# A vision block on eight cores: unread transposes before the normalised rows, other orders of the attention's steps, a split last sum

## What was changed

There are six parts. (1) While the rows are normalised, TensorE makes 34 transposes of the unit matrix into a bank that nobody reads. (2) The eight copies of the sums go through their elements in another order. (3) The lists of stages of TensorE (odd steps), ScalarE and VectorE (even steps) are put in other orders. (4) The splits of weights hang on other stages: of the four pieces of a group the second, third and fourth are split sooner on VectorE, GpSimd's subtractions (`aside`) come one step sooner, and the splits and early matmuls of the output projection are spread otherwise. (5) GpSimd adds the bias to the second tile only once the expert weights of the first are applied (`lw_ready`); `positive` waits only for values above zero, so the first tile's addition stays right behind its normalisation. (6) The last tile's low-rank sum for its first half is drawn before the second half of the last base product, and the last half of the final sum is made and stored in two pieces.

```diff
+IDLE_PRODUCTS = 34
-WO_TAIL = {(-1, "t"): [(0, 0, 0)], (0, "kvB"): [(0, 0, 1), (0, 1, 0)], (0, "t"): [(0, 1, 1)], (0, "s"): [(0, 2, 0), (0, 2, 1)], (0, "v"): [(0, 3, 0)], (1, "qa"): [(0, 3, 1)], (1, "pt"): [(1, 0, 0), (1, 0, 1)]}
+WO_TAIL = {(-1, "qc"): [(0, 0, 0)], (-1, "s"): [(0, 0, 1)], (0, "kvB"): [(0, 1, 0)], (0, "t"): [(0, 1, 1)], (0, "pt"): [(0, 2, 0)], (1, "qa"): [(0, 2, 1)], (1, "qc"): [(0, 3, 0)], (1, "t"): [(0, 3, 1), (1, 0, 0)], (1, "v"): [(1, 0, 1)]}
...
     def copy(act, q, i):
-        a(m.hT.rearrange("p a (c j) -> p j c a", c=SEQS)[:, js], pH(q, i), ACT.Copy).then_inc(m.h_copied, 1)
+        a(m.hT.rearrange("p a (c j) -> p a c j", c=SEQS)[:, :, :, js], pH(q, i).rearrange("p j c a -> p a c j"), ACT.Copy).then_inc(m.h_copied, 1)
...
+    def idle_products(pe):
+        for _ in range(IDLE_PRODUCTS):
+            nc.tensor.transpose(m.bank[2][:, 0:P], m.ident[:], m.ident[:])
...
     # TensorE, the odd steps
-            [("qa", 0), ("q5", 0), ("q6", 0), ("qc", 0), ("t", 1), ("pt", 2), ("kvA", None), ("kvR", None), ("v", 2), ("s", 1)],
+            [("qa", 0), ("q5", 0), ("q6", 0), ("kvA", None), ("qc", 0), ("t", 1), ("pt", 2), ("kvR", None), ("v", 2), ("s", 1)],
     # ScalarE, the even steps
-        run([("kvc", None), ("kg", None), ("ke", None), ("tc", 1), ("qe", 0), ("d", None), ("se", 1), ("o", 2)],
+        run([("kvc", None), ("kg", None), ("tc", 1), ("ke", None), ("d", None), ("qe", 0), ("se", 1), ("o", 2)],
     # VectorE, the even steps
-        run([("kr", None), ("ptm", 2), ("tl", 1), ("qm", 0), ("sm", 1), ("qr", 0), ("kd", None), ("qd", 0), ("sp", 1)],
+        run([("kr", None), ("tl", 1), ("ptm", 2), ("qm", 0), ("kd", None), ("sm", 1), ("qr", 0), ("qd", 0), ("sp", 1)],
...
-    def base(pe, t, y):
+    def base(pe, t, y, chunks=range(KC)):
-        for c in range(KC):
+        for c in chunks:
-    def lora(pe, t):
+    def lora(pe, t, ys=(0, 1)):
-        for y in range(2):
+        for y in ys:
...
     def add_bias(pool, t):
         pool.wait_ge(xn_ready, t + 1)
+        positive(pool, lw_ready, t)
...
+    PARTS_OUT = [(t, y, slice(y * HALF, (y + 1) * HALF)) for t in range(TILES) for y in range(2)]
+    t_last, y_last, span = PARTS_OUT.pop()
+    PARTS_OUT += [(t_last, y_last, slice(a, a + HALF // 2)) for a in range(span.start, span.stop, HALF // 2)]
     # finish and store go by PARTS_OUT: one sum and one store for each part
...
-            for at, pieces in (((n - 1, "o"), w[:1]), ((n, "kvc"), w[1:2]), ((n, "d"), w[2:3]), ((n, "o"), w[3:]), ((n, "o"), aux),):
+            for at, pieces in (((n - 1, "o"), w[:1]), ((n - 1, "o"), w[1:2]), ((n, "kvc"), w[2:3]), ((n, "qe"), w[3:]), ((n, "o"), aux),):
                 highs.setdefault(at, []).extend(pieces)
-            for at, pieces in (((n - 1, "qd"), w[:1]), ((n, "kr"), w[1:2]), ((n, "sp"), w[2:3]), ((n, "sp"), w[3:]),):
+            for at, pieces in (((n - 1, "qd"), w[:1]), ((n - 1, "sp"), w[1:2]), ((n, "qm"), w[2:3]), ((n, "qr"), w[3:]),):
                 lows.setdefault(at, []).extend(pieces)
-            aside += [(at, k) for at, pieces in ((n + 2, aux),) for k in pieces]
+            aside += [(at, k) for at, pieces in ((n + 1, aux),) for k in pieces]
-        wo_highs = {(STEPS - 2, "kg"): [0], (STEPS - 2, "qe"): [1], (STEPS - 1, "qe"): [2], (STEPS, "kg"): [3], (STEPS, "tc"): [4], (STEPS, "o"): [5]}
-        wo_lows = {(STEPS - 2, "qm"): [0], (STEPS - 2, "qd"): [1], (STEPS, "kr"): [2], (STEPS, "qm"): [3], (STEPS, "sp"): [4], (STEPS + 2, "kr"): [5]}
+        wo_highs = {(STEPS - 2, "kvc"): [0], (STEPS - 2, "kg"): [1], (STEPS - 2, "se"): [2], (STEPS - 1, "qe"): [3], (STEPS, "ke"): [4], (STEPS, "o"): [5]}
+        wo_lows = {(STEPS - 2, "kr"): [0], (STEPS - 2, "qr"): [1], (STEPS - 1, "qm"): [2], (STEPS, "kd"): [3], (STEPS, "qr"): [4], (STEPS + 1, "tl"): [5]}
...
             norm["rows"](pe)
+            norm["idle_products"](pe)
             norm["transposes"](pe)
...
-            out["base"](pe, 1, 1)
-            out["lora"](pe, 1)
+            out["base"](pe, 1, 1, range(KC // 2))
+            out["lora"](pe, 1, (0,))
+            out["base"](pe, 1, 1, range(KC // 2, KC))
+            out["lora"](pe, 1, (1,))
```

More of the change, by code:

```diff
@@ L499, in low @@
             nc.vector.tensor_tensor(columns(m.xl, t, j), features(t, j), columns(m.xh, t, j), ALU.subtract).then_inc(x_lo, 1)
-    return dict(rows=rows, keep=keep, moments=moments, variances=variances, root=root,
+    return dict(rows=rows, idle_products=idle_products, keep=keep, moments=moments, variances=variances, root=root,
                 normalise=normalise, normalise_act=normalise_act, transposes=transposes,
@@ L1200, in lw_low @@
         v.tensor_tensor(lwl[:, t, :], LWT[:, 0:P], lwh[:, t, :], ALU.subtract).then_inc(lw_lo, 1)
+    PARTS_OUT = [(t, y, slice(y * HALF, (y + 1) * HALF)) for t in range(TILES) for y in range(2)]
+    t_last, y_last, span = PARTS_OUT.pop()
+    PARTS_OUT += [(t_last, y_last, slice(a, a + HALF // 2)) for a in range(span.start, span.stop, HALF // 2)]
     def finish(dve, t):
         dve.wait_ge(hb_ready, t + 1)
[L1204 to L1207, removed]
+        for tt, y, at in PARTS_OUT:
+            if tt == t:
+                dve.wait_ge(f_done, 2 * t + y + 1)
+                hs = m.ht[:, t, at]
+                v.tensor_tensor(hs, F[t][y][:, at.start - y * HALF:at.stop - y * HALF], hs, ALU.add).then_inc(fin_ready, 1)
     def store(eng, t):
-        for y in range(2):
-            eng.wait_ge(fin_ready, 2 * t + y + 1)
-            eng.dma_start(io["out"][t * P:(t + 1) * P, cols(y)], m.ht[:, t, cols(y)]).then_inc(out_done, 16)
+        for i, (tt, _, at) in enumerate(PARTS_OUT):
+            if tt == t:
+                eng.wait_ge(fin_ready, i + 1)
+                eng.dma_start(io["out"][t * P:(t + 1) * P, at], m.ht[:, t, at]).then_inc(out_done, 16)
     def stored(eng):
-        eng.wait_ge(out_done, 16 * 2 * TILES)
+        eng.wait_ge(out_done, 16 * len(PARTS_OUT))
     return dict(project=project, x_transpose=x_transpose, gates=gates, base=base, lw_transpose=lw_transpose, lora=lora,
```

## The computation

```python
h = tok(A_abslog, A_phase, x, 1024)           # a kernel of 1024 steps for each sequence and position
h = h + attn(layernorm(h), Wq, Wk, Wv, Wo)    # 32 query heads, 8 key/value heads, 128 wide
h = h + ffn(layernorm(h), gate_w, base_w, base_b, lora_A, lora_B)

# tok:  A = exp(A_abslog + 1j*A_phase); K[c,h,l] = 2*Re sum_n C[c,h,n]*(A-1)/log(A) * A**l
# attn: q, k, v = x @ Wq, x @ Wk, x @ Wv;  g = log_sigmoid(k) / 16
#       o = 0.5 * window_softmax(rope(q), rope(k), v) + 0.5 * gla_scan(softmax(q), softmax(k), v, g)
#       return bf16(o) @ Wo
# ffn:  logits = x @ gate_w.T; the best 2 of 8 experts, softmax of their logits as weights w
#       return x @ base_w.T + base_b + 2 * sum_e w_e * (x @ lora_A[e].T) @ lora_B[e].T
```

## Baseline

| | us |
|---|---|
| median of the runs | 326.44 |
| lowest of the runs | 325.55 |
| the profiled execution, its own time | 327.73 |
| span of its slowest core (core 3) | 325.8 |
| spans of all its cores | 319.7 to 325.8 |
| busy: PE, DVE, ACT, POOL | 283.4, 257.8, 211.1, 48.0 |

### Its profile

How to read it: one execution, slowest core, us unless ns; L and a number is a source line. 1 busy time by engine, 2 the same in 40 slices (tenths; PEclk the granted TensorE clock), 3 DMA queues, 4 the chain that set the end, 5 groups by cost and what they waited for, 6 DMA issues and landing times.

```text
span 325.8 us, 5849 instructions; the slowest of 8 cores (319.7 to 325.8 us)
## 1 busy us (share of the span) xinstructions
PE 283.4 (87%) x2030; PEld 169.9 (52%) x2030; DVE 257.8 (79%) x491; ACT 211.1 (65%) x551; POOL 48.0 (15%) x41
## 2 busy tenths in 40 slices
PE   0066499899999799899999899998799999999895
PEld 0065484564764664765755655754444434445452
DVE  6999688998998798898898798969985587459241
ACT  6986645387987787888879779586965465312100
POOL 8477000000005005005013013000000000022000
PEclk9999779999999999999999999999999999999999
DMA  7999969945422943943935910544268997000011
GB/s 74 214 236 204 222 208 249 320 107 177 116 81 75 257 184 87 264 170 113 275 129 147 318 58 0 203 186 140 121 256 239 314 317 294 0 0 2 0 66 65
DMA packets 11405, 52.85 MB, mean 162 GB/s; under 512 B 1648, under 2 KB 2288, under 8 KB 9328
## 3 DMA queue, kind: packets, MB, share of 16 engines
q1 hardware_dynamic: 10080, 49.29, 48.7%
q0 software_dynamic: 1152, 3.15, 6.8%
q10 hardware_dynamic: 144, 0.04, 0.1%
HBM read 54.57 MB, written 1.05 MB: 171 GB/s over the span
## 4 chain that ended last, share of the span: by engine, by line
PE 48%; DVE 29%; issue 11%; ACT 7%; DMA 4%; DVEq 0%; SPq 0%; ACTq 0%
PE bank L1060 9%; PE bank L713 7%; PE bank L715 7%; PE bank L714 7%; DVE group L634 4%; DVE group L570 4%; DMA work<-in_wo 4%; ACT work L852 2%; DVE work L949 2%; PE bank L835 2%; DVE work L935 2%; PE bank L1096 2%; PE bank L1094 2%; PE bank L1095 2%; PE bank L816 1%
## 5 line engine op out<-in xcount | busy, mean ns | idle before, releaser
L713 PE MATMUL bank<-group,x_high 128*128 128x512 f16 (+1 forms) x248 | 81.4, 328 | 0.1
L714 PE MATMUL bank<-group,x_high 128*128 128x512 bf16 (+1 forms) x248 | 81.2, 328 | 0.0
L715 PE MATMUL bank<-group,x_low 128*128 128x512 f16 (+1 forms) x248 | 81.2, 328 | 0.0
L1060 PE MATMUL bank<-group,oT 128*128 128x512 f16 (+1 forms) x256 | 56.8, 379 | 1.3 <-DVE group L634 0.7
L570 DVE TENSOR_TENSOR group<-stage,group 128x1536 bf16<-128x1536 f32 x28 | 48.5, 1751 | 0.0
L1060 PEld LDWEIGHTS bank<-group,oT 128*128 128x128 bf16 x256 | 24.7, 98 | 31.4 <-issue 2.2
L852 ACT ACTIVATE work<-bank,work 128x128 f32<-128x128 f32 x64 | 22.7, 375 | 22.6 <-issue 16.5
L548 ACT ACTIVATE group<-stage 128x1536 f16<-128x1536 f32 x24 | 36.6, 1527 | 0.0
L634 DVE TENSOR_TENSOR group<-stage,group 128x2048 bf16<-128x2048 f32 x12 | 27.4, 2287 | 8.4 <-ACT group L629 8.4
L713 PEld LDWEIGHTS bank<-group,x_high 128*128 128x128 f16 x248 | 24.2, 98 | 18.6 <-issue 5.3
L715 PEld LDWEIGHTS bank<-group,x_low 128*128 128x128 f16 x248 | 24.3, 98 | 16.5
(11 more groups left out here) (191 smaller groups left out, 528.2 us busy)
## 6 DMA issues: line engine op xcount, KB each, us to landing
stage<-in_wqkv SPq DMA_DIRECT2D x32, 768.0 KB, 10.0
stage<-in_wo SPq DMA_DIRECT2D x12, 1024.0 KB, 7.3
stage<-in_base SPq DMA_DIRECT2D x8, 512.0 KB, 5.0
work<-in_wo SPq DMA_DIRECT2D x4, 1024.0 KB, 14.5
group<-in_wqkv POOLq DMA_DIRECT2D x8, 384.0 KB, 20.7
out_rows<-h_rows SPq DMA_DIRECT2D x4, 256.0 KB, 2.3
stage<-in_ag SPq DMA_DIRECT2D x1, 544.0 KB, 5.4
bias<-in_base_b SPq DMA_DIRECT2D x1, 512.0 KB, 32.5
```

Of the source, the lines that this page charges most:

```text
L713: mm(out, xh[:, c, tok], wv[0], start=(c == 0), stop=False, skip_group_check=True)
L714: mm(out, xh[:, c, tok], wv[1], start=False, stop=False, skip_group_check=True)
L715: last = mm(out, xl[:, c, tok], wv[0], start=False, stop=(c == KC - 1), skip_group_check=True)
L1060: last = nc.tensor.matmul(Y[t][y][:], m.oT[:, t, head, :], w, start=(head == 0 and part == 0), stop=(head == HEADS - 1 and part == 1))
```

## A guess before measuring

Behind the opening stage TensorE was taken to bound the kernel; 1.6 + 0.2 + 3 + 1 + 0.2 = 6 us took 326.4 to 320.4 us. It predicted 320.6 us, between 315.5 and 325.5.

## Measured

The kernel now needs 2.5% less time.

The kernel after takes 317.85 us (317.75 to 317.98), against 325.74 us before (325.55 to 326.44): a ratio of 0.9753, with a 95% interval of 0.9734 to 0.9772. That is about 8 us less. The profiled execution took 317.75 us, and its cores' spans lie between 314.9 and 315.9 us, where those of before lay between 319.7 and 325.8 us. The metric is the slowest core, so a part of the gain is that no core falls behind.

The account below looks back on a forecast made before the run.

Parts of the forecast that it names:

- the start: Before and in the first products: 34 unread transposes fill TensorE's 3.57 us idle gap and hold its clock; counted 1.6 us.
- the end: Kernel's end: putting off GpSimd's second-tile bias addition gives 1 us, splitting the last sum 0.2 us at most.
- the term for the middle: Attention: new orders and earlier subtractions remove a third of TensorE's idle time, some 10 us; counted 3 us.
- the copies: Opening stage: the other order of the eight copies gives perhaps 0.2 us.
- The way to a slower end: Attention: GpSimd's earlier subtractions hold VectorE's softmax chain once per group, for six groups; about 334 us; slower given 0.05.
- this term, counted at 1 us: Kernel's end: a small VectorE operation takes 2.24 us beside GpSimd's second-tile bias addition, which is put off; 1 us.
- The split of the last sum: Kernel's end: splitting the last sum, 0.69 us, into two halves and two stores gives 0.2 us at most.

## Afterwards

### Why the prediction was right

The prediction was 320.6 us (its terms add up to 320.4), with a range of 315.5 to 325.5; 317.85 us lies inside it. Faster by over 2% happened; it had been given 0.40, and a time within 2% had been given 0.55. The terms for the start and the end had the right mechanism and were small. That the term for the middle came near is luck, since its mechanism was not seen.

**The main cause.** The largest single part of the 8 us that a run shows is the waits of ScalarE for late pieces of the last layer's weights. In the kernel before, GpSimd frees the staging slots of these pieces late, the loads that wait for the slots come late, and ScalarE stood waiting for 0.4 us on one core and for 6.4 us on the slowest; each core lost another amount, and the slowest sets the time. That GpSimd is behind them shows in the old kernel with GpSimd's subtractions alone moved a step sooner: there no core waited for a piece, though the time rose to 332.9 us for a reason told below. With only ScalarE's copy of the second piece put off in the old kernel, these waits vanished and the time fell to 324.0 us (ratio 0.9906, interval 0.987 to 0.9941), by about 3 us. On the slowest core these waits are 4.3 of the 5.6 us by which the four heads with such pieces became shorter: they took 95.9 us, 91.6 with the copy put off, and 90.3 in the new kernel. Taking the unread transposes out of the new kernel costs 2.4 us, and putting the old end back costs 2.1 us. The three make up most of the 8 us, if parts that were measured one by one may be added.

The new kernel removes the waits by letting GpSimd work a step sooner, and this pays only together with the new list of TensorE, which starts GpSimd 1.24 us later within the step, just past VectorE's scaling of the queries. With the old list of TensorE alone put back the kernel took 355.0 us: GpSimd then met these four operations, which went from 1.14 to 4.87 us while TensorE waited 4.74 us. Not all of that is GpSimd's: with the old list and most of GpSimd's work cut, a head still took 23.7 us instead of 22.6.

**The start: counted 1.6 us, and 0.2 for the copies; the transposes measured 2.4.** The step was right: the idle time lowered the clock (0.50, the 1.2 GHz level, around 40 us) and the transposes hold it (1.00, the 2.4 GHz level, in the same stretch). The loss also differed from core to core before (the first head began at 47.9 to 49.3 us; after, at 47.1 to 47.5), which a count on one core leaves out. The copies alone were not run; a pair of them takes 0.85 us instead of 1.07 in the traces. The Trainium skill, "TensorE: Matmul & The Clock Gate", section "Part 4: PE-mode transpose", says that the full clock does not engage for transposes. This trace does not bear it out for a clock that is already full: through a stretch of 36 to 40 us that held nothing but transposes the granted clock was 1.00. Whether transposes alone would raise it, no run here shows.

**The middle: counted 3 us, a third of TensorE's idle time.** The reason given for the third, that engines in strict order trade one wait for another, named no wait. The wait that mattered, worth about 3 us by the run above, is ScalarE's for late pieces, and the prediction had looked at TensorE's idle time alone; that the loss differs from core to core (0.4 to 6.4 us) stood in the cores' spans. What else the middle gave nearly cancels on the slowest core: the first head became 1.5 us longer, with the new places of the splits, and the last one 1.9 us shorter, nearly all of it by the new list of TensorE (21.2 us with the old list put back, 19.4 with the new).

**The way to a slower end, 334 us, was real.** The prediction named it: GpSimd's earlier subtractions hold up VectorE once per group of weights. It counted six holds of 2.24 us, where the trace has five pairs of subtractions, and added them to the whole forecast, not to the gains of the start alone, as it says. With that one line changed alone in the old kernel the time was 332.9 us. With the new places of the splits as well it was 358.1 us, and 334.8 us when most of GpSimd's work was cut out of that kernel with its order left, so that 23 of those us are contention. The change escapes it by TensorE's list, which the prediction had counted only as one of several orders. The Trainium skill, "GPSIMD Engine Reference", section "1. Specifications", states that GpSimd shares its SBUF interfaces with VectorE and that they contend when a VectorE instruction has two SBUF inputs. The traces agree: beside GpSimd, operations with an input from PSUM keep their 0.68 us, and with the old list of TensorE put back, of the four scalings, which have two SBUF inputs, the two that started behind a subtraction took 2.21 and 2.20 us, about as long as the subtractions (2.28 and 2.16), where the two that started ahead of it took 0.35.

**The end: counted 1.2 us, measured 2.1.** The step was right: a VectorE operation on 64 elements per partition takes 0.22 us instead of 2.24 once GpSimd's addition is out of its way, and TensorE's wait of 1.2 us for the expert weights is gone. Mis-sized was this term, counted at 1 us: from the residual sum to the last matmul it is now 35.37 us where it was 36.84, 1.5 us less. The split of the last sum was put at 0.2 us at most: from the last matmul to the end of the span it is 3.2 us where it was 3.3 in the old kernel, and 3.5 to 3.7 us on three cores of the new kernel with the old end put back, so the split and its stores are worth between 0.1 and 0.5 us.

**What stays open.** Why the new places of the splits lengthen the first head, and how the new lists of ScalarE and VectorE save 2.1 us between the last head and the output projection's end (with the old ones put back the kernel took 321.8 us), was not taken apart. The copies, the new places of the output projection's splits and its early matmuls were not run alone.

### What to carry to other kernels

When a kernel's cores differ in time though all do the same work, look core by core for waits on transfers: a ring slot that is freed late moves the next load into the time in which it is needed. Before moving work on GpSimd, list which VectorE operations will run beside it and whether both of their inputs lie in SBUF; the same subtractions cost VectorE nothing beside operations that read PSUM and 3.7 us beside four scalings of two SBUF tensors, and what starts GpSimd may be a list entry of a third engine. Such parts have to be judged together: of this change's parts one alone gave 332.9 us and two together 358.1, where the whole gave 317.9.

### What the runs showed of the hardware

In these traces a VectorE operation on two SBUF tensors that started behind an instruction of GpSimd waited for that one's end, however small its own work: 64 elements per partition took 2.33 us beside an addition of 2.35 us, and a scaling of 0.35 us took 2.21 us beside a subtraction of 2.28 us. It goes the other way too: GpSimd's pair of subtractions takes 4.22 us beside PSUM reads and 5.73 us when it meets VectorE's splits. A wait of TensorE of 4.74 us cost more than itself, since the granted clock in the 4 us after it was 0.50. Unread transposes of f32, 34 of them in 3.88 us, held the granted clock at 1.00; without them it was 0.50 and the 16 transposes behind took 3.68 us instead of 1.97.
